# A transformer layer on eight cores: the quantised feed-forward as seven block products, with the weight sum, the weight factors, the residual loads and one rounding moved

## The chip, the cores and the metric

One Trainium2 chip, all 8 cores, each with 2048 of the 16384 tokens. No core sends another anything. Time is device microseconds of the slowest core.

## The reference

```python
x = L0_attn_x                       # (2, 8192, 2048) fp32
xn = layernorm(x)
# attention among the 16 heads of one token, head size 128 (rope is applied to q and k
# alike within a token, so that it drops out of their scores)
q, k, v = xn @ wq.T, xn @ wk.T, xn @ wv.T
attn = softmax(q . k / sqrt(128)) . v  @ wo.T
# quantised feed-forward
w_scale = max(mean(|weight|), 1e-6)
w_quant = clip(round(weight / w_scale), -1, 1)
x_quant = clip(round(xn * 127 / max|xn|), -127, 127)
ffn = (x_quant @ w_quant.T) * w_scale * max|xn| / 127
out = x + attn + ffn
```

## The kernel before

A core treats its tokens in two halves h of 1024, in ten stages (`STAGES`, line 33): queries, keys, values of half 0, then of half 1; attention output SO and feed-forward SF of half 0; the same of half 1. A stage has 32 groups: 16 output blocks `ob` of 128 rows, each with two token tiles `t` of 512. A group is 16 matmuls 128x128 by 128x512 bf16 (`project`, line 405) into one of four PSUM banks `mm[n % 4]`; it waits for the eviction of group n - 4. The attention itself runs in batches of 32 tokens between the groups of another stage (`ATT_STAGE`): half 0 beside the queries of half 1, half 1 beside SO of half 0. For each group there: `scores`, `turn` and `mix` on TensorE, `row_max`, `turned`, `row_scale` on VectorE, `exponent`, `mask_bank`, `mixed` on ScalarE, `norm` on GpSimd. `turn(s)` waits for the norm of batch s and for VectorE's copy of batch s - 1.

Every engine runs its own program in order, over the same list of groups; so an operation that waits holds all behind it.

The feed-forward weights pass three times: 32 pieces of 128x1024 are summed by magnitude (`abs_sum`: ten in the values of half 0, 22 in the queries of half 1), the scale comes out of one tiny matmul (`WS_AT`), then the 32 pieces are loaded again, made ternary (`quant_weight`, two VectorE operations) and stored to `wfq` (`ternary_store`, on SP's queue), to be loaded as bf16 units in SF (`f_load`). The projection weights are loaded with a cast from GpSimd's queue (`w_load`); W has five buffers.

In SO, beside the matmuls, the tokens of the residual are turned into SF's input, tile by tile: `xr_load` (SP), `centre_residual` (GpSimd), `quantise_tile` (VectorE: multiply, round by adding and taking away 1.5 * 2^23, clip to `XQ`). `o_out` adds the group's result to the residual tile. In half 0 there is a single buffer `tb[0]`, so centring s waits for the clip of s - 1; in half 1 two. The order on VectorE in group s of SO is: row_max(s+2), turned(s), quantise_tile(s-1), row_scale(s+2), o_out(s-1). On GpSimd: norm(s+2), centre_residual(s). The first token tile of SF waits for 31 quantised tiles, the second for 32.

In SF `ffn_out` scales a group out of PSUM, `add_y` (GpSimd) adds it to the tile, `out_store` (SP) stores it. The residual tiles of half 1 go to the same places; their loads follow all the stores of half 0 on SP's queue:

```python
            for s in range(NBATCH):
                xr_load(h, s)
                if s >= 24 and s % 2 == 0:
                    f_load(h, (s - 24) // 2)
```

Of the kernel before, what the change touches and what calls it, by code (L numbers as in the profile page):

```python
# [15 lines left out]
D = 2048  # L16
# [20 lines left out]

GROUPS = []
for _h, _st in STAGES:
    if (_h, _st) == (0, SQ):  # L40
        GROUPS += [(0, SQ, ob, t) for t in range(2) for ob in range(NW)]
        GROUPS += [(0, SQ, ob, t) for ob in range(NW, NOB) for t in range(2)]
    else:
        GROUPS += [(_h, _st, ob, t) for ob in range(NOB) for t in range(2)]
INDEX = {g: n for n, g in enumerate(GROUPS)}
NSTART = 2 * NW


def unit(h, st, ob):
    return STAGES.index((h, st)) * NOB + ob  # L50


def unit_done(u):
    h, st = STAGES[u // NOB]
    return max(INDEX[h, st, u % NOB, 0], INDEX[h, st, u % NOB, 1]) + 1
# [5 lines left out]


LOADS = []
_seen = {}
for _u in range(160):
    _key = (_u % NW, STAGES[_u // NOB][1] == SF)
# [6 lines left out]
for _n, (_h, _st, _ob, _t) in enumerate(GROUPS):  # L73
# [6 lines left out]
    if ON_ACT[-1]:  # L80
# [8 lines left out]
SUM_AT = [INDEX[0, SV, 6 + p, 0] for p in range(10)]  # L89
SUM_AT += [first(1, SQ) + s for s in range(22)]  # L90
WS_AT = first(1, SQ) + 23
QUANT_AT = [first(1, SQ) + 26 + k for k in range(6)]
QUANT_AT += [first(1, SK) + 2 * k for k in range(26)]
PIECES_AT = {}
for _p, _n in enumerate(SUM_AT + QUANT_AT):
    PIECES_AT[_n] = _p
XN_AT = {first(0, SK) + 8 + (i * 7) // 4: i for i in range(32)}
# [5 lines left out]
def build_nc():  # L103
# [8 lines left out]
    wfq_d = nc.dram_tensor("wfq", [NOB, 128, D], BF16, kind="Internal").ap()  # L112
# [35 lines left out]
    epsc = sb("epsc", [128, 1], F32)  # L148
    wsc = sb("wsc", [128, 4], F32)
# [19 lines left out]
    wqb = [BBb[:, 1024 * i:1024 * (i + 1)] for i in range(2)]  # L169
    yx = [G[:, 1792 + 512 * i:1792 + 512 * (i + 1)] for i in range(2)]  # L170
    tb = [G[:, 2816:3328], G[:, 0:512]]

# [23 lines left out]
    d_wq = [sem(f"d_wq{i}") for i in range(2)]  # L196
# [13 lines left out]
    v_ev = sem("v_ev")  # L210
    v_mx = sem("v_mx")
# [3 lines left out]
    v_xq = sem("v_xq")  # L215
    a_rs = sem("a_rs")
# [29 lines left out]
    def wf_buf(p):  # L246
        return (wf_early if p < 10 else wf_late)[p % 2]
# [16 lines left out]
    def sync_prog(e):  # L264
# [25 lines left out]
        def piece_load(p):  # L290
            if p == 10:
                e.wait_ge(v_wa, 10)
                e.wait_ge(v_xn, 32)
            elif 2 <= p < 34:
                e.wait_ge(v_wa, p - 1)
            elif p >= 34:
                e.wait_ge(v_wq, 2 * (p - 34) + 2)
            if p in (32, 33):
                e.wait_ge(v_wa, 33)
            e.dma_start(out=wf_buf(p),  # L300
                        in_=w_in[SF][p % 32 // 2, :, (p % 2) * 1024:(p % 2 + 1) * 1024]
                        ).then_inc(d_wf[p % 2], 16)

        def ternary_store(k):
            e.wait_ge(v_wq, 2 * k + 2)
            if k >= 2:
                e.wait_ge(d_wq[k % 2], 16 * (k // 2))
# [673 lines left out]
```

## Time and profile before

| | before |
|---|---|
| runs | 1217.37, 1243.97, 1316.13 us, median 1243.97 |
| the profiled execution | 1218.33 us, span 1216.8 us on its slowest core |
| spans of the cores | 1212.8 to 1216.8 us |
| granted TensorE clock, mean | 0.996 to 0.998 |
| busy, share of the span | TensorE 97%, VectorE 46%, GpSimd 29%, ScalarE 24% |
| DMA | 190.15 MB, mean 156 GB/s |
| HBM | read 230.85 MB, written 25.20 MB |
| chain that ended last | TensorE 92%, DMA 5% |

Stages by the timeline: queries of half 0 to 149 us, keys to 260, values to 370, queries of half 1 (with attention) to 510, keys to 620, values to 731, SO of half 0 (with attention) to 873, its SF to 984, SO of half 1 to 1101.6, its SF to 1212.

How to read it: busy time of TensorE is matmul time, and the matmuls are pipelined, so 97% says only that it seldom stands. Where it stands, and what it waits for, is read from the waits; the granted clock is 1.00 at 2.4 GHz and 0.50 at 1.2 GHz. A line is that of the kernel printed above.

### The profile page before, as it was taken

What the parts mean: (1) busy time and instruction counts of PE and PEld (TensorE: products, weight loads), DVE (VectorE), ACT (ScalarE), POOL (GpSimd) and SP (SyncE); (2) the same over time, 40 slices, a digit from 0 to 9 for tenths busy, and PEclk for the clock granted to TensorE, in tenths of its full rate; (3) what the DMA queues carried; (4) which work ended last, traced back from release to release, by engine and by line L of the source; (5) the groups of instructions that cost most, each with busy time, mean ns of one, the idle gap of its engine ahead of it and who ended that gap; (6) DMA issues with size and microseconds to landing.
All of it is one profiled execution on the core that took longest, in us unless ns stands there. A gap on an engine that the chain in (4) does not pass through costs nothing.

```text
span 1216.8 us, 18506 instructions; the slowest of 8 cores (1212.8 to 1216.8 us)
## 1 busy us (share of the span) xinstructions
PE 1177.2 (97%) x6208; PEld 569.6 (47%) x6300; DVE 563.7 (46%) x857; ACT 286.1 (24%) x810; POOL 348.4 (29%) x358
## 2 busy tenths in 40 slices
PE   3899999999999999999999999999999989999998
PEld 2444444444445555544444445555544434444443
DVE  4568412212436665644343316888622229873221
ACT  4655300000006666400000015555200000000000
POOL 0010012323223323101111105555433434432333
PEclk9999999999999999999999999999999999999999
DMA  9599655657987786899998864555454579543442
GB/s 246 123 220 240 114 106 119 123 120 150 189 180 180 180 181 138 180 217 202 185 201 180 161 121 104 110 135 131 105 178 159 140 181 233 84 124 121 163 149 78
DMA packets 64123, 190.15 MB, mean 156 GB/s; under 512 B 7584, under 2 KB 7712, under 8 KB 61984
## 3 DMA queue, kind: packets, MB, share of 16 engines
q0 software_dynamic: 18432, 67.12, 35.0%
q1 hardware_dynamic: 45600, 121.85, 32.6%
q8 instruction: 53, 0.87, 0.3%
q14 instruction: 38, 0.31, 0.1%
HBM read 230.85 MB, written 25.20 MB: 210 GB/s over the span
## 4 chain that ended last, share of the span: by engine, by line
PE 92%; DMA 5%; issue 1%; DVE 1%; SPq 1%; POOL 0%; POOLq 0%; DVEq 0%
PE mm L428 88%; DMA KV<-x 3%; PE tr L469 1%; PE av L482 1%; PE sc L453 1%; PE tr L472 1%; DMA G<-xr 1%; DMA BA<-wf 1%; DMA W<-wq 1%; SPq L268 0%; DVE G L655 0%; DVE G L672 0%; DVE BB L600 0%; DVE KV L619 0%; DVE BB L603 0%
## 5 line engine op out<-in xcount | busy, mean ns | idle before, releaser
L428 PE MATMUL mm<-R,W 128*128 128x512 bf16 x5029 | 1112.0, 380 | 11.7 <-DVE G L680 4.6
L428 PEld LDWEIGHTS mm<-R,W 128*128 128x128 bf16 x5120 | 498.2, 98 | 596.1 <-issue 11.3
L619 DVE CAST KV<-mm 128x512 bf16<-128x512 f32 x64 | 44.2, 691 | 246.6 <-PE mm L428 246.6
L792 ACT ACTIVATE KV<-mm 128x512 bf16<-128x512 f32 x64 | 38.2, 597 | 384.3 <-PE mm L428 384.3
L672 DVE SCALAR_TENSOR_TENSOR G<-mm,wsc,S 128x512 f32<-128x512 f32 x64 | 48.0, 750 | 171.1 <-PE mm L428 171.1
L812 ACT ACTIVATE G<-sc,nmax 128x128 bf16<-128x128 f32 x256 | 90.4, 365 | 110.4 <-DVE nmax L627 100.7
L884 POOL TENSOR_TENSOR G<-G,rsum 128x512 bf16<-128x512 bf16 x64 | 66.2, 1035 | 156.9 <-DVE rsum L636 156.9
L904 POOL TENSOR_TENSOR KV<-KV,G 128x512 f32<-128x512 f32 x60 | 75.9, 1266 | 119.9 <-DVE G L672 119.6
L898 POOL TENSOR_TENSOR G<-KV,BA 128x512 f32<-128x512 f32 x60 | 75.8, 1267 | 37.1 <-DVE R L660 19.1
L655 DVE TENSOR_TENSOR G<-G,BB 128x512 f32<-128x512 f32 x64 | 60.7, 948 | 28.9 <-POOL G L898 28.3
L870 POOL DMA_DIRECT2D W<-wv x32 | 24.3, 759 | 171.3 <-PE mm L428 167.5
L870 POOL DMA_DIRECT2D W<-wk x32 | 20.7, 646 | 164.6 <-PE mm L428 164.3
L627 DVE TENSOR_REDUCE nmax<-sc 128x4 f32<-128x512 f32 x64 | 44.1, 689 | 31.9 <-PE sc L453 31.7
L870 POOL DMA_DIRECT2D W<-wq x32 | 18.0, 562 | 131.2 <-PE mm L428 92.0
L812 ACT ACTIVATION_READ_ACCUMULATOR G<-sc,nmax 128x1 f32 x256 | 51.9, 203 | 0.0
L570 DVE TENSOR_TENSOR R<-G,BB 128x512 bf16<-128x512 f32 x32 | 25.5, 804 | 47.2 <-POOL G L877 47.2
L524 DVE BATCH_NORM_STATS2 stats<-KV 128x6 f32<-128x512 f32 x64 | 39.8, 677 | 11.1 <-DMA KV<-x 11.1
L643 DVE COPY G<-tr 128x1024 bf16<-128x1024 bf16 x64 | 43.6, 681 | 1.2 <-PE tr L472 1.1
L821 ACT ACTIVATE R<-av 128x512 bf16<-128x512 f32 x64 | 38.8, 606 | 13.6 <-PE av L482 13.6
L877 POOL TENSOR_TENSOR G<-G,BA 128x512 f32<-128x512 f32 x32 | 40.6, 1276 | 1.1 <-DMA G<-xr 0.5
L680 DVE TENSOR_TENSOR KV<-mm,KV 128x512 f32<-128x512 f32 x60 | 40.4, 673 | 0.2 <-issue 0.2
L798 ACT ACTIVATE sc<-maskn 128x512 f32<-128x512 bf16 x62 | 38.4, 619 | 0.6
(65 smaller groups left out, 564.5 us busy)
## 6 DMA issues: line engine op xcount, KB each, us to landing
G<-wf SPq DMA_DIRECT2D x37, 512.0 KB, 7.1
KV<-x SPq DMA_DIRECT2D x16, 1024.0 KB, 11.8
W<-wq POOLq DMA_DIRECT2D x32, 512.0 KB, 8.0
W<-wk POOLq DMA_DIRECT2D x32, 512.0 KB, 7.3
W<-wv POOLq DMA_DIRECT2D x32, 512.0 KB, 7.4
W<-wo POOLq DMA_DIRECT2D x32, 512.0 KB, 5.8
W<-wfq SPq DMA_DIRECT2D x32, 512.0 KB, 3.7
KV<-xr SPq DMA_DIRECT2D x60, 256.0 KB, 3.8
```

Of the source, the lines that this page charges most:

```text
L428: m = e.matmul(mm[n % 4][:], W[u % NW][:, c * 128:(c + 1) * 128], mov, start=(c == 0), stop=(c == KC - 1))
L619: e.tensor_copy(qk_out(h, stg_, ob, t), bank_view(n, stg_)).then_inc(v_ev, 1)
L627: e.tensor_reduce(nmax[:, n % 4, :], sc[b % 2][:].rearrange("p (j c) -> p j c", c=128), axis=AX.X, op=ALU.max, negate=True).then_inc(v_mx, 1)
L643: e.tensor_copy(ATV[b % 2], tr[:]).then_inc(v_tr, 1)
L655: e.tensor_tensor(buf, buf, BB[:, t * 512:(t + 1) * 512], ALU.mult).then_inc(v_dq, 1)
L672: e.scalar_tensor_tensor(tb[s % 2], mm[n % 4][:], wsc[:, 0:1], S[:, (s % 2) * 512:(s % 2 + 1) * 512], ALU.mult, ALU.mult).then_inc(v_ev, 1)
L812: m = e.activation(Abuf[b % 3][:, j * 128:(j + 1) * 128], sc[b % 2][:, j * 128:(j + 1) * 128], AF.Exp, bias=nmax[:, n % 4, j:j + 1], accum ...
L870: e.dma_start(out=W[u % NW][:], in_=w_in[stg_][u % NOB]).then_inc(d_w[u % NW], 16)
L877: e.tensor_tensor(xt[i % 2], xt[i % 2], BA[:, i // 16 * 512:i // 16 * 512 + 512], ALU.add).then_inc(g_xn, 1)
L884: e.tensor_tensor(A, A, rsum[:, n % 4, :].unsqueeze(2).to_broadcast([128, 4, 128]), ALU.mult).then_inc(g_norm, 1)
L898: e.tensor_tensor(tb[s % 2 if h else 0], y_tile(s), BA[:, (s % 2) * 512:(s % 2 + 1) * 512], ALU.add).then_inc(g_d, 1)
L904: e.tensor_tensor(y_tile(s), y_tile(s), tb[s % 2], ALU.add).then_inc(g_y, 1)
```

## The change

- SF computes each block of the product by Strassen's scheme: weights and tokens are split in 2x2 blocks (output blocks ob and ob + 8; the two halves of the contraction; the two token tiles), and seven products of 8 matmuls replace eight. The order `SEQ` gives 56 products per half. Three banks hold a block: product 2 is copied out (`keep_m2`, ScalarE), 4 adds onto it and is the tile y21, 7 adds on; 5, 3 and 6 share the second bank; 1 has the third. Integers up to 254 are exact in bf16.
- The weight factors: `quant_weight` makes the four quarters of a block in four buffers (`quad`, in BB and S), `factors` (GpSimd) forms the five sums, and seven pieces per block are stored (`quad_stores`, `finish_quad`). `QUANT_AT` spreads the 32 pieces over all three stages of half 1.
- The token factors: `differ` (GpSimd) forms two differences in place, from group 18 of SO on; `sum_tokens` and `sum_tokens_6` (VectorE) and `sum_tokens_7` (GpSimd) form three sums at the start of SF.
- All 32 pieces are summed in keys and values of half 0.
- Residual tiles 0 to 11 of half 1 are asked for between the stores of half 0.
- In half 1 `round_tile` (ScalarE, two operations) rounds; VectorE multiplies in `quantise_tile` and clips two groups later in `clip_tile`.
- The first product of SF waits for all 32 tiles and for the last four evictions; the first four groups of half 1's SO wait for the last block's additions.

```diff
+SEQ = [(b, m) for b in range(2) for m in (2, 5, 4, 3)]
+SEQ += [(b, m) for b in range(2) for m in (1, 7, 6)]
+SEQ += [(b, m) for b in range(2, 8) for m in (2, 5, 1, 4, 3, 7, 6)]
...
-SUM_AT = [INDEX[0, SV, 6 + p, 0] for p in range(10)]
-SUM_AT += [first(1, SQ) + s for s in range(22)]
-WS_AT = first(1, SQ) + 23
-QUANT_AT = [first(1, SQ) + 26 + k for k in range(6)]
-QUANT_AT += [first(1, SK) + 2 * k for k in range(26)]
+SUM_AT = [first(0, SK) + (15 * p) // 8 for p in range(32)]
+WS_AT = first(0, SK) + 61
+QUANT_AT = [first(1, SQ) + 1 + (11 * k) // 4 for k in range(32)]
...
+FACTOR_AT = {n + 1: k for k, n in enumerate(QUANT_AT)}
...
         for h in range(2):
             for s in range(NBATCH):
-                xr_load(h, s)
+                if h == 0 or s >= 12:
+                    xr_load(h, s)
                 if s >= 24 and s % 2 == 0:
                     f_load(h, (s - 24) // 2)
...
-            for s in range(NBATCH):
-                if s % 2 == 0 and s >= 2 and s // 2 + NW - 1 < NOB:
-                    f_load(h, s // 2 + NW - 1)
-                out_store(h, s)
+            for q, (b, m) in enumerate(SEQ):
+                if q % 2 == 0 and q >= 2 and q // 2 + NW - 1 < NPROD // 2:
+                    f_load(h, q // 2 + NW - 1)
+                if m in Y_AT:
+                    out_store(h, Y_AT[m](b))
+                if h == 0 and b >= 2 and m == 6:
+
+                    xr_load(1, 2 * (b - 2))
+                    xr_load(1, 2 * (b - 2) + 1)
...
+        def product(h, q):
...
+            if b < 2 and m in (1, 2, 5):
+
+                for g in range(4):
+                    e.wait_ge(v_ev, EVICTED[last(h, SO) - g])
+                e.wait_ge(a_exp, 2 * NBATCH)
+            if q == 0:
+                e.wait_ge(v_xq, (h + 1) * NBATCH)
...
+            elif m == 4:
+                e.wait_ge(a_c2, i + 1)
+                e.wait_ge(g_x34, 16 * (h + 1))
+            elif m == 3:
+                e.wait_ge(v_e, i + 1)
+                e.wait_ge(g_x34, 16 * (h + 1))
+            elif m == 7:
+                e.wait_ge(v_y[0], i + 1)
+                e.wait_ge(g_x7, 8 * (h + 1))
...
         def quant_weight(p):
             k = p - 32
+            j, b = k % 4, k // 4
             e.wait_ge(d_wf[p % 2], 16 * (p // 2 + 1))
-            if k >= 2:
-                e.wait_ge(d_wq[k % 2], 16 * (k // 2))
-            e.tensor_scalar(wqb[p % 2], wf_buf(p), wsc[:, 2:3], None,
+            if b >= 1:
+
+                e.wait_ge(d_q[j], 16 * b * (2 if j < 2 else 1))
...
+        def sum_tokens(h, k):
+
+            if k == 0:
+                e.wait_ge(v_xq, (h + 1) * NBATCH)
+                e.wait_ge(p_mm, last(0, SO) + 1 if h == 0 else last(0, SF) + 1)
+            c = slice(2 * k, 2 * k + 2)
+            xq = XQ[h][:].rearrange("p (i c n) -> p i c n", i=2, n=HALF)
+            e.tensor_tensor(XS[h][:, 0:4096].rearrange("p (c n) -> p c n", n=512)[:, c, :],
+                            xq[:, 0, c, 0:512], xq[:, 1, c, 512:1024], ALU.add
+                            ).then_inc(v_x1, 1)
...
+        def round_tile(s):
+
+            buf = tb[s % 2]
+            e.wait_ge(v_dq, 2 * NBATCH + s + 1)
+            e.activation(buf, buf, AF.Identity, bias=magic[:, 0:1]).then_inc(a_rd, 1)
+            e.wait_ge(a_rd, 2 * s + 1)
+            e.activation(buf, buf, AF.Identity, bias=magic[:, 1:2]).then_inc(a_rd, 1)
...
+        def factors(k):
...
+            else:
+                e.tensor_tensor(q21, q21, q11, ALU.subtract).then_inc(g_q, 1)
+                e.wait_ge(g_q, 5 * b + 3)
+                e.wait_ge(d_q[0], 16 * (2 * b + 1))
+                e.tensor_tensor(q11, q21, csum, ALU.add).then_inc(g_q, 1)
+                e.wait_ge(d_q[1], 16 * (2 * b + 1))
+                e.tensor_tensor(q22, q12, csum, ALU.add).then_inc(g_q, 1)
+
+        def differ(h, s):
+
+            e.wait_ge(v_xq, h * NBATCH + s + 1)
+            c = s // 2 - 8
+            if s % 2 == 0:
+                e.tensor_tensor(xblock(h, 1, 0, c), xblock(h, 1, 0, c), xblock(h, 0, 0, c),
+                                ALU.subtract).then_inc(g_x34, 1)
+            else:
+                e.tensor_tensor(xblock(h, 0, 1, c), xblock(h, 0, 1, c), xblock(h, 1, 1, c),
+                                ALU.subtract).then_inc(g_x34, 1)
...
             if stg_ == SO:
-                centre_residual(h, 2 * ob + t)
+                s = 2 * ob + t
+                centre_residual(h, s)
+                if s >= 18:
+                    differ(h, s - 2)
+                if s == NBATCH - 1:
+                    differ(h, s - 1)
+                    differ(h, s)
```

## Rows read from the trace of the kernel before

**Rows 1.** The chain of waits: start us, us, what.

```profile
1101.57 10.74 PE mm L428 x49
1112.36 10.74 PE mm L428 x49
```

**Rows 2.** Timeline, second half's attention output: start, us, engine, line, operation [idle before, releaser].

```profile
997.34 2.48 POOL L898 TENSOR_TENSOR G<-G,BA 128x512 f32<-128x512 f32 x2 [10.76 <-DMA G<-xr]
...
1002.18 10.20 PE L428 MATMUL mm<-R,W 128*128 128x512 bf16 x35 [4.63 <-DVE G L680]
```

**Rows 3.** Busy time by stretch: PE, PEld, DVE, ACT, POOL; then PEclk, DMA share, GB/s.

```profile
1002.20:1007.20 5.00, 5.00 (x12) 1.70 (x13) 4.58 (x7) 0.00 (x0) 2.42 (x3) 0.50 0.98 152
```

**Rows 4.** Timeline, one round of the first half's attention output.

```profile
859.83 0.17 DVE L636 RECIPROCAL rsum<-sums 128x4 f32<-128x4 f32 x1
...
860.14 1.04 POOL L884 TENSOR_TENSOR G<-G,rsum 128x512 bf16<-128x512 bf16 x1 [2.09 <-DVE rsum L636]
...
861.14 1.27 POOL L898 TENSOR_TENSOR G<-KV,BA 128x512 f32<-128x512 f32 x1
861.41 0.68 DVE L643 COPY G<-tr 128x1024 bf16<-128x1024 bf16 x1
...
862.51 0.69 DVE L655 TENSOR_TENSOR G<-G,BB 128x512 f32<-128x512 f32 x1 [0.42 <-POOL G L898]
...
864.19 0.17 DVE L636 RECIPROCAL rsum<-sums 128x4 f32<-128x4 f32 x1
...
864.59 0.39 PE L469 MATMUL tr<-ident_s,G 128*128 128x128 bf16 x4
```

**Rows 5.** Groups by line, shapes apart: busy us, mean ns | idle before.

```profile
L884 POOL TENSOR_TENSOR G<-G,rsum 128x512 bf16<-128x512 bf16 x64 | 66.2, 1035 | 156.9 <-DVE rsum L636 156.9
...
L680 DVE TENSOR_TENSOR KV<-mm,KV 128x512 f32<-128x512 f32 x60 | 40.4, 673 | 0.2 <-issue 0.2
...
L792 ACT ACTIVATE KV<-mm 128x512 bf16<-128x512 f32 x64 | 38.2, 597 | 384.3 <-PE mm L428 384.3
...
L603 DVE SCALAR_TENSOR_TENSOR BB<-G,wsc,BB 128x1024 bf16<-128x1024 f32 x16 | 20.6, 1284 | 1.7
```

**Rows 6.** Timeline, last groups of the second half's attention output.

```profile
1091.87 2.49 POOL L898 TENSOR_TENSOR G<-KV,BA 128x512 f32<-128x512 f32 x2 [4.31 <-DMA KV<-xr]
1093.24 1.67 DVE L655 TENSOR_TENSOR G<-G,BB 128x512 f32<-128x512 f32 x1 [1.21 <-POOL G L898]
...
1095.16 0.33 SPq L324 DMA_DIRECT2D KV<-xr  x1
...
1098.92 1.26 POOL L898 TENSOR_TENSOR G<-KV,BA 128x512 f32<-128x512 f32 x1 [4.56 <-DMA KV<-xr]
```

**Rows 7.** Timeline, end of the first half's attention output.

```profile
873.28 7.07 PE L428 MATMUL mm<-R,W 128*128 128x512 bf16 x32
...
875.09 0.68 DVE L680 TENSOR_TENSOR KV<-mm,KV 128x512 f32<-128x512 f32 x1
```

**Rows 8.** Busy time by stretch: values of half 0; feed-forward of half 0; keys of half 1.

```profile
260.00:370.00 110.00, 109.42 (x507) 50.13 (x516) 36.92 (x45) 10.46 (x23) 31.94 (x34) 1.00 0.80 163
925.00:955.00 30.00, 29.84 (x138) 13.62 (x139) 6.75 (x9) 0.00 (x0) 11.38 (x9) 1.00 0.50 164
520.00:610.00 90.00, 89.58 (x411) 40.79 (x418) 37.61 (x43) 7.76 (x13) 11.10 (x14) 1.00 0.95 203
```

**Rows 9.** DMA issues: out, in, engine, count, KB each, us to landing.

```profile
wfq<-BB SPq DMA_DIRECT2D x32, 256.0 KB, 6.3
```

**Rows 10.** Timeline, queries of the second half, a group with a quantised piece.

```profile
484.79 1.04 POOL L884 TENSOR_TENSOR G<-G,rsum 128x512 bf16<-128x512 bf16 x1 [3.28 <-DVE rsum L636]
...
487.48 0.74 DVE L600 TENSOR_SCALAR BB<-G,wsc 128x1024 bf16<-128x1024 f32 x1
...
490.92 0.68 DVE L643 COPY G<-tr 128x1024 bf16<-128x1024 bf16 x1
...
494.32 0.39 PE L469 MATMUL tr<-ident_s,G 128*128 128x128 bf16 x4
```

More of the change, by code:

```diff
@@ L42 @@
         GROUPS += [(0, SQ, ob, t) for ob in range(NW, NOB) for t in range(2)]
+    elif _st == SF:
+        GROUPS += [(_h, SF, q, 0) for q in range(NPROD)]
     else:
@@ L46, with last @@
 NSTART = 2 * NW
+AHEAD = 8
+UNITS = []
+BASE = {}
+for _h, _st in STAGES:
+    BASE[_h, _st] = len(UNITS)
+    UNITS += [(_h, _st, i) for i in range(NPROD // 2 if _st == SF else NOB)]
 def unit(h, st, ob):
-    return STAGES.index((h, st)) * NOB + ob
+    return BASE[h, st] + (ob // 2 if st == SF else ob)
+DONE = {}
+for _n, (_h, _st, _ob, _t) in enumerate(GROUPS):
+    DONE[unit(_h, _st, _ob)] = max(DONE.get(unit(_h, _st, _ob), 0), _n + 1)
 def unit_done(u):
-    h, st = STAGES[u // NOB]
-    return max(INDEX[h, st, u % NOB, 0], INDEX[h, st, u % NOB, 1]) + 1
+    return DONE[u]
 def first(h, st):
     return INDEX[h, st, 0, 0]
+def last(h, st):
+    return max(n for (gh, gs, _, _), n in INDEX.items() if (gh, gs) == (h, st))
 LOADS = []
 _seen = {}
-for _u in range(160):
-    _key = (_u % NW, STAGES[_u // NOB][1] == SF)
+for _u, (_h, _st, _i) in enumerate(UNITS):
+    _key = (_u % NW, _st == SF)
     _seen[_key] = _seen.get(_key, 0) + 1
@@ L195, in build_nc @@
     d_wf = [sem(f"d_wf{i}") for i in range(2)]
-    d_wq = [sem(f"d_wq{i}") for i in range(2)]
+    d_q = [sem(f"d_q{i}") for i in range(5)]
     d_xr = [sem(f"d_xr{i}") for i in range(4)]
@@ L210, in build_nc @@
     v_ev = sem("v_ev")
+    a_c2 = sem("a_c2")
+    v_e = sem("v_e")
+    v_f = sem("v_f")
+    v_y = [sem(f"v_y{i}") for i in range(4)]
+    v_g = sem("v_g")
+    v_x1 = sem("v_x1")
+    v_x6 = sem("v_x6")
+    v_t = sem("v_t")
+    g_q = sem("g_q")
+    g_x34 = sem("g_x34")
+    g_x7 = sem("g_x7")
     v_mx = sem("v_mx")
@@ L246, in wf_buf, with piece_src, xblock, xsum @@
     def wf_buf(p):
-        return (wf_early if p < 10 else wf_late)[p % 2]
+        return (wf_early if p < 32 else wf_late)[p % 2]
+    def piece_src(p):
+        if p < 32:
+            ob, part = p // 2, p % 2
+        else:
+            ob, part = QUAD[p % 4][0] + (p - 32) // 4, QUAD[p % 4][1]
+        return w_in[SF][ob, :, part * 1024:(part + 1) * 1024]
+    BANKS = [(mm[0], mm[1], mm[2]), (mm[3], sc[0], sc[1])]
+    XS = [R[1], R[2]]
+    def xblock(h, i, j, c):
+        at = (8 * i + c) * HALF + j * 512
+        return XQ[h][:, at:at + 512]
+    def xsum(h, k, c):
+        at = k * 4096 + c * 512
+        return XS[h][:, at:at + 512]
+    X1, X6, X7 = range(3)
+    stored, count = {}, [0] * 4
+    for h in range(2):
+        for s in Y_ORDER:
+            count[s % 4] += 1
+            stored[h, s] = count[s % 4]
     def qk_out(h, st, ob, t):
@@ L414, in project @@
                     e.wait_ge(v_xn, 16 * t + 16)
-            if stg_ == SF and ob == 0:
-                e.wait_ge(v_xq, h * NBATCH + 31 + t)
             if stg_ == SO and ob == 0:
                 e.wait_ge(a_av, h * NBATCH + 16 * (t + 1))
-            if n >= 4:
+            if (h, stg_) == (1, SO) and n - first(h, stg_) < 4:
+                for k in range(4):
+                    e.wait_ge(v_y[k], 8)
+                e.wait_ge(v_f, 8)
+            elif n >= 4:
                 e.wait_ge(evictor(n - 4), EVICTED[n - 4])
@@ L738, in vector_prog @@
                 s = 2 * ob + t
+                if h == 1 and s >= 2:
+                    clip_tile(h, s - 2)
                 if s >= 1:
```

310 lines of the change are left out of this document (237 added, 73 removed).

## The prediction, made before the changed kernel ran

> **What bounds the kernel now.** I read the cores' spans first (1212.8 to 1216.8 us, granted clock 0.996 to 0.998, so one core stands for all), then the chain of waits, the waits of TensorE, the timeline around each change of stage, and the busy time by stage. The chain is TensorE: 50 matmuls every 10.79 us, 0.2158 us each, semaphore waits between groups included [rows 1]. What it loses after the start-up is mostly one place. At the start of the second half's attention output the residual is asked for only after the stores; GpSimd gets it at 997.34, and TensorE stands still for 4.63 us until VectorE's first eviction frees a bank [rows 2]. The granted clock is then 0.50, 1.2 GHz, for 5 us [rows 3]: 2.5 us more.
>
> A second loop is invisible in the shares but as long as TensorE's. In the first half's attention output a group takes 4.35 us on TensorE (transposes 864.59 and the group before). The chain reciprocal, GpSimd norm, GpSimd centring, VectorE multiply, round, clip, reciprocal also closes on itself: 859.83 to 864.19, 4.36 us [rows 4]. Each link waits only for the one before. GpSimd's two idle microseconds per group lie inside this loop.
>
> **The change part by part.**
>
> *Fewer matmuls.* Per half 32 groups of 16 become 56 products of 8: 512 to 448. Over both halves 128 x 0.2158 = 27.6 us off TensorE's path. Inside the stage the bank waits hold: a product is 1.73 us, and what the third, fourth, sixth and seventh wait for is one ScalarE copy (0.60) or one VectorE operation on a bank (0.67), each one product or more earlier [rows 5]. GpSimd adds four tiles of 1.26 us [rows 6] per 12.1 us. No steady stall: 0.
>
> *Residual between stores.* Tiles 0 to 11 of the second half are there when the stage begins. This removes 4.6 us and the 2.5 us at the low clock: -7.1 us. First to be late then is the store of the last tiles, with two groups in hand.
>
> *GpSimd's differences in the first half's attention output.* From group 18 on, differ() follows centre_residual() at once. Its price is that of a bf16 128x512 operation of two inputs, 1.04 us [rows 5]. VectorE's multiply, also two SBUF inputs, is released by the same centring about 0.1 us later. Just this meeting is in the trace: two GpSimd operations back to back, 1091.87 to 1094.36, and the multiply released by the first recorded as 1.67 us, ending at 1094.91, 0.55 us after the second, where it takes 0.69 alone [rows 4, 6]. So I forecast that the multiply is held until differ() ends: centring ends 862.41, differ() would end 863.45, the multiply 864.00 in place of 863.20. That is 0.80 us per group, in a loop with no slack. The Trainium skill (SBUF — State Buffer, Who interferes with whom) says that a DVE instruction with two SBUF inputs contends with a GpSimd instruction that reads SBUF, whatever the type; by that rule the bf16 difference, of which no row shows a meeting, holds the multiply as the fp32 centring does, and the forecast stands.
>
> Fourteen differ() calls (groups 18 to 31) meet a multiply: 14 x 0.80 = 11.2 us on the last tile. TensorE has 2.5 us in hand against VectorE's copy (861.41 + 0.68 against the transpose at 864.59) [rows 4], so it falls behind by about 8.2 - 2.5 = 5.7 us inside the stage, and the rest appears at its end. There the new code makes the first product wait for all 32 tiles and for the last eviction, which a rotating bank hid before. That eviction ends at 875.77, and TensorE went on at 873.28 [rows 7]: 2.5 us even with no blocking. differ(30) starts as the last multiply ends and holds the clip: 0.8. Together 2.5 + 11.2 + 0.8 = 14.5 us, of which 8.8 is one idle stretch. A shorter idle of 4.6 us was followed by 5 us at 1.2 GHz, so 2.5 us more.
>
> *The same boundary in the second half.* The multiply isn't in such a loop there: the centring waits for a clip two tiles back, and TensorE's group of 3.45 us covers both. But the last residual tile is still asked for behind a weight load, at 1095.16, and is centred at 1098.92 to 1100.18 [rows 6]. Then differ() to 1101.2, multiply to 1101.8, ScalarE's two roundings (2 x 0.7) to 1103.2, clip to about 1103.7, eviction (0.67) to 1104.5; TensorE was there at 1101.57 [rows 1]. Cost 3.0 us. Before, VectorE rounded in one pass, and the first group did not wait for the last tile.
>
> *Other boundaries.* The second attention output waits for the last product's addition: 0.9. At the end, an addition of 0.67 and half a microsecond of blocking stand ahead of the old tail: 1.2. The four token sums (128x1024 bf16) stand ahead of the fifth product's addition. The nearest rows are a scalar_tensor_tensor of that size at 1.28 us [rows 5] and the copy from PSUM, 0.68 [rows 4]. Four of them with GpSimd's in between end 3.6 to 8 us into the stage, and product 3 needs the addition after them at 5.2. So 0 to 3.5 us per half; the first is hidden by the low clock, and I take 0.5. By the Trainium skill (VectorE: DVE Perf Modes, Mode 2×_1P) a tensor_tensor whose tensors are all 16-bit runs two elements a cycle; with the page's 0.96 GHz that is an estimate of 0.7 us a sum, and this term would be 0; at the 1.28 of the row it would be 1 or more.
>
> *Weight sum and factors.* The 32 sums move into keys and values of the first half, where VectorE is a third busy: 0. The pieces' loads raise the DMA share there from 0.80 to about 0.9, and the second half's keys ran at 0.95 with no TensorE wait [rows 8]: 0. The factors are the risk. On the fourth quarter of a quad GpSimd runs three 128x1024 operations (about 2 x 1.035 each) after its norm. Counted from a quantisation at 487.48, that norm ends at 484.79 + 1.04 + 2 x 4.35 = 494.5, the second operation at 498.7. Its store lands 6.3 us on [rows 9], at 505. The next quad's first quantisation, three groups on at 500.5, needs that buffer. VectorE is held 4.5 us, and TensorE has 2.7 in hand (copy ends 491.60, transpose 494.32) [rows 10]. This happens twice in the queries' stage: up to 2 x 1.8, more if landings are slower. The landing of 6.3 comes from a busier stretch; I take 2.5 for both (0 to 8). Later quads have three groups in hand: 0.
>
> *Sum.* Span 1216.8, time 1218.3 with what lies around it. 1218.3 - 27.6 - 7.1 = 1183.6; + 14.5 + 2.5 + 3.0 + 0.9 + 1.2 + 0.5 + 2.5 = 1208.7. The median shown, 1243.97, is of three runs between 1217.37 and 1316.13, and this execution is near their lowest; a median taken the same way could lie 2% above the sum.
>
> **The rivals.**
>
> *B, no holding.* differ() runs beside the multiply, or loses the race to it. For it: no row has a bf16 GpSimd operation against this multiply. Against it: the meeting at 1093.24. The first boundary then costs 2.5 and no low clock: 1183.6 + 2.5 + 3.0 + 0.9 + 1.2 + 0.5 + 2.5 = 1194, and 1190 if the factors are hidden.
>
> *C, the clock and the second boundary.* As forecast, but the 3.0 us idle of the second half also brings the low clock (2.5), the factors cost 8, the token sums 3.5 twice: 1208.7 + 2.5 + 5.5 + 6.5 = 1223. Still within 2%.
>
> *D, slower: the feed-forward weights arrive late.* A unit of 512 KB now serves 3.45 us, not 6.9. First half: 28 units, 32 stores, 12 residual tiles and the rows are some 29 MB, in 97 us 300 GB/s. The stage moved 164 GB/s at a DMA share of 0.50; the second half's keys 203 GB/s at 0.95, with casting loads [rows 8]. If 203 were the rate here, the stage would take 147 us in place of 97, and the second half's 23 MB 113 us: 1208.7 + 50 + 16 = 1275. It decides from about 240 GB/s down. For it: doubled loads in 2 KB pieces. Against it: 164 at 0.50 points to 330, and each load has eight products of time.
>
> *E, the change doesn't do what it says:* the residual still comes late, because GpSimd's first centring waits for all 32 additions. Four banks give 13.8 us and the centring needs 5, so I leave it 2 in 100: 1216.
>
> **How the numbers follow.** Forecast 0.50, B 0.27, C 0.13, D 0.08, E 0.02. The predicted time is 1209, its own range 1202 to 1215. For eight in ten the range takes in B and C, and the spread of the runs above the sum: 1189 to 1227. Faster by over 2% (what a measurement of this kernel can tell from no change) is below 1194: most of B and a little of the forecast, 0.28. Slower by over 2% is above 1243: D and a little of C, 0.10. Within 2%: 0.62.
>
> **What would show it.** Right: in the first half's attention output, the multiply at about 1.5 us from group 19 on and a group pace of 5.15; TensorE idle over 8 us before the first product and a granted clock of 0.50 after it; about 3 us idle before the second half's first product; no wait at the second attention output beyond 1 us; products at 1.73. Wrong: multiplies of 0.69 throughout (B), idle ended by a weight transfer inside the products (D), VectorE held by a factor's store for over 7 us in the queries (C). The forecast fails most cheaply if the loop has slack that I don't see, as every 0.1 us per group is 1.4 us.

## The result, and the profile after

The changed kernel takes 1212.53 us (median of six runs, 1210.18 to 1213.29), the kernel before 1217.81 beside it. The ratio is 0.996, 95% interval 0.9949 to 0.9971: some 5 us less, within 2%. The profiled execution took 1212.27 us. (The median of 1243.97 shown ahead of the prediction came from three runs, two of them disturbed; with more runs it is 1217.81.)

The spans of the cores are 1205.8 to 1210.6 us. Parts 1, 4 and 6 of the page, the last two in part:

```profile
PE 1153.0 (95%) x6084; PEld 557.3 (46%) x6172; DVE 620.1 (51%) x905; ACT 341.6 (28%) x890; POOL 488.6 (40%) x448
...
PE 84%; DMA 6%; DVE 4%; issue 3%; POOL 2%; SPq 1%; ACT 1%; DVEq 0%; POOLq 0%; ACTq 0%
...
W<-wfq SPq DMA_DIRECT2D x56, 512.0 KB, 4.8
```

TensorE's busy share fell from 97% to 95% on a shorter span, and its share of the chain from 92% to 84%: 27.6 us of matmuls are gone, and most of what they left is filled with waiting. TensorE's waits on the slowest core, 4 (what it waited for: us in total, times, longest):

```profile
PE mm L598 <- issue: 8.8, 1, 8.8
```

The next long one, before the second half's feed-forward, is listed with 4.6 us. On this core some matmul records are missing from the trace, the first of each feed-forward among them (shown below); the two waits were 8.4 and 4.4 us.

Core 4 of both kernels, stage by stage, from the timeline (us):

| stretch | before | after | difference |
|---|---|---|---|
| start to the third group | 50.7 | 51.2 | +0.5 |
| from there to the first scores, at the end of half 0's values | 311.0 | 315.0 | +4.0 |
| from there to the first scores of half 1 | 361.9 | 362.0 | 0 |
| first half's attention output, to the first product | 147.0 | 163.2 | +16.2 |
| from there to the end | 344.2 | 319.2 | -24.9 |
| span | 1214.8 | 1210.6 | -4.2 |

**The first half's attention output**, one round of the changed kernel (start, us, engine, line, operation, and in brackets the idle before it with its releaser); it answers to [rows 4]:

```profile
862.63 1.15 POOL L1202 TENSOR_TENSOR R<-R 128x512 bf16<-128x512 bf16 x1
...
862.78 1.55 DVE L834 TENSOR_TENSOR G<-G,BB 128x512 f32<-128x512 f32 x1 [0.74 <-POOL G L1172]
...
868.00 1.55 DVE L834 TENSOR_TENSOR G<-G,BB 128x512 f32<-128x512 f32 x1 [0.74 <-POOL G L1172]
```

The difference (line 1202) runs from 862.63 to 863.78, and the multiply, 0.69 us in [rows 4], now takes 1.55 and ends at 864.33, 0.55 after it. The round is 5.22 us instead of 4.36. At the end of the stage:

```profile
882.55 0.38 PE L655 MATMUL av<-G 128*128 128x128 bf16 x4 [0.36 <-DVE G L822]
...
886.71 1.55 DVE L834 TENSOR_TENSOR G<-G,BB 128x512 f32<-128x512 f32 x1 [0.91 <-POOL G L1172]
887.67 1.60 POOL L1202 TENSOR_TENSOR R<-R 128x512 bf16<-128x512 bf16 x1
888.37 1.19 DVE L840 TENSOR_SCALAR G<-G 128x512 f32<-128x512 f32 x1
...
890.01 0.68 DVE L916 TENSOR_TENSOR KV<-mm,KV 128x512 f32<-128x512 f32 x1
...
891.33 0.14 PEld L598 LDWEIGHTS mm<-R,W 128*128 128x128 bf16 x2 [8.57 <-issue]
891.74 5.44 PE L598 MATMUL mm<-R,W 128*128 128x512 bf16 x17 [8.81 <-issue]
```

TensorE has nothing to do from 882.93 to about 891.37: the multiply is held by the difference, and the rounding after it by the next one (1.19 us; alone it takes 0.43). The first matmul on record begins at 891.74, but its record isn't the product's first. The product's first two weight loads begin at 891.33, this core's trace has 4027 matmuls of line 554 where six of the eight cores have 4096, and on core 7, whose records are complete, the first matmul follows its weight load by 0.04 us:

```profile
890.38 0.68 DVE L916 TENSOR_TENSOR KV<-mm,KV 128x512 f32<-128x512 f32 x1
...
891.70 0.14 PEld L598 LDWEIGHTS mm<-R,W 128*128 128x128 bf16 x2 [8.57 <-issue]
891.74 1.87 PE L598 MATMUL mm<-R,W 128*128 128x512 bf16 x4 [8.43 <-DVE KV L916]
```

There 0.68 us pass between the last eviction and the first matmul, and on core 4, counted with the missing one, the same (890.69 to 891.37). At the second boundary of core 4 it is 0.78 (1105.48 to 1106.26). The tables here count from the first matmul so found. The granted clock after it, and after the second boundary (columns as in [rows 3]):

```profile
891.80:895.00 3.20, 3.20 (x8) 1.12 (x8) 3.20 (x4) 0.00 (x0) 2.92 (x2) 0.50 0.76 292
1106.47:1110.10 3.63, 3.63 (x10) 1.27 (x10) 3.63 (x4) 0.38 (x1) 3.24 (x3) 0.53 0.00 0
```

It is 0.50 from 891.37 to 895.0, 3.6 us, which costs 1.8; and from 1106.6 to 1110.0, 3.4 us, which costs 1.7.

**The second half's end**, which answers to [rows 6]:

```profile
1101.02 1.15 POOL L1205 TENSOR_TENSOR R<-R 128x512 bf16<-128x512 bf16 x1
1101.16 1.56 DVE L834 TENSOR_TENSOR G<-G,BB 128x512 f32<-128x512 f32 x1 [0.96 <-POOL G L1172]
...
1103.62 0.72 ACT L1070 ACTIVATE G<-G,magic 128x512 f32<-128x512 f32 x1
...
1104.79 0.69 DVE L916 TENSOR_TENSOR KV<-mm,KV 128x512 f32<-128x512 f32 x1
...
1106.47 6.81 PE L598 MATMUL mm<-R,W 128*128 128x512 bf16 x23 [4.62 <-DVE KV L916]
```

The multiply is held here too, ScalarE's two roundings follow, and TensorE stands for 4.4 us (4.62 by the records, without the missing first matmul). The 4.63 us of [rows 2] at the start of this stage are gone; 1.19 us are left there (line 907's addition).

**A stall that I had not foreseen** is in the keys of the first half:

```profile
141.80 0.43 SPq L373 DMA_DIRECT2D BB<-rows  x1
142.28 2.13 SPq L391 DMA_DIRECT2D G<-wf  x2
```

```profile
161.56 1.22 DVE L751 TENSOR_REDUCE S<-G 128x1 f32<-128x1024 f32 x1 [22.73 <-DMA G<-wf]
...
167.29 1.26 PE L554 MATMUL mm<-R,W 128*128 128x512 bf16 x4 [1.99 <-DVE KV L798]
```

Here stand SP's queue, then VectorE and TensorE. The first weight piece is asked for at 142.28, behind the loads of two rows, and lands at 161.5. VectorE stands 22.73 us at the first sum (line 751), its evictions behind it, and TensorE after them.

### The profile page after: what moved, and what is told of

It is laid out like the page before. It is cut to its first block, busy times and chain, and to the rows that moved or that the text cites. A ratio compares the mean times of both kernels' runs of the same rounds, so it can differ in the third digit from the quotient of the medians.

```text
span 1210.6 us, 19114 instructions; the slowest of 8 cores (1205.8 to 1210.6 us)
## 1 busy us (share of the span) xinstructions
PE 1153.0 (95%) x6084; PEld 557.3 (46%) x6172; DVE 620.1 (51%) x905; ACT 341.6 (28%) x890; POOL 488.6 (40%) x448
## 4 chain that ended last, share of the span: by engine, by line
PE 84%; DMA 6%; DVE 4%; issue 3%; POOL 2%; SPq 1%; ACT 1%; DVEq 0%; POOLq 0%; ACTq 0%
PE mm L554 64%; PE mm L598 12%; PE sc L598 4%; DMA KV<-x 3%; DMA G<-wf 2%; DVE G L834 2%; POOL G L1172 1%; PE tr L640 1%; PE sc L624 1%; PE av L655 1%; PE tr L643 1%; DMA W<-wq 1%; DVE G L840 1%; DMA KV<-xr 0%; DMA wfq<-BB 0%
## 5 line engine op out<-in xcount | busy, mean ns | idle before, releaser
L554 PE MATMUL mm<-R,W 128*128 128x512 bf16 x4027 | 891.4, 379 | 8.4 <-DVE KV L798 2.0
L554 PEld LDWEIGHTS mm<-R,W 128*128 128x128 bf16 x4096 | 397.6, 98 | 472.8 <-issue 8.3
L598 PE MATMUL mm<-R,W 128*128 128x512 bf16 x628 | 144.7, 385 | 14.0 <-issue 8.8
L598 PEld LDWEIGHTS mm<-R,W 128*128 128x128 bf16 x640 | 63.2, 99 | 91.2 <-issue 18.7
L834 DVE TENSOR_TENSOR G<-G,BB 128x512 f32<-128x512 f32 x64 | 69.3, 1082 | 48.0 <-POOL G L1172 47.2
L1081 ACT ACTIVATE G<-mm 128x512 f32<-128x512 f32 x16 | 9.6, 597 | 178.0 <-PE mm L598 178.0
L598 PE MATMUL sc<-R,W 128*128 128x512 bf16 x250 | 58.5, 379 | 0.3
L751 DVE TENSOR_REDUCE S<-G 128x1 f32<-128x1024 f32 x32 | 38.7, 1211 | 30.3 <-DMA G<-wf 30.3
L744 DVE TENSOR_TENSOR R<-G,BB 128x512 bf16<-128x512 f32 x32 | 25.2, 793 | 44.6 <-POOL G L1149 44.6
```

What stands on the lines that cost most here:

```text
L554: m = e.matmul(mm[n % 4][:], W[u % NW][:, c * 128:(c + 1) * 128], mov, start=(c == 0), stop=(c == KC - 1))
L598: r = e.matmul(bank[:], W[u % NW][:, at:at + 128], mov, start=(c == 0 and m in (1, 2, 5)), stop=(c == 7), skip_group_check=True)
L834: e.tensor_tensor(buf, buf, BB[:, t * 512:(t + 1) * 512], ALU.mult).then_inc(v_dq, 1)
```

## The experiments

All are edits of the changed kernel. Times are medians; a ratio is to the kernel before on the same chip, with its 95% interval. Each kernel's slowest core is the one shown unless another is named.

The time of the slowest core also holds two things that most of these edits don't touch: when a core begins its third group (49.3 to 54.7 us over these runs), and what it loses in the keys and values of the first half (0 to 7.5 us). So a second number stands beside the time: from the first scores to the end of the span, the mean of the eight cores in the profiled execution. For the changed kernel it is 845.3 us (its cores lie between 844.4 and 846.8), for the kernel before 852.4.

### Without the first half's differences

```diff
-                if s >= 18:
+                if h == 1 and s >= 18:
                     differ(h, s - 2)
-                if s == NBATCH - 1:
+                if h == 1 and s == NBATCH - 1:
```

The waits for them in that half go too, so its feed-forward is computed with wrong tokens.

> The changed kernel without GpSimd's 32 half-0 calls' worth of work: the 16 differences of the first half are left out (products 3, 4, 6 and 7 of that half then read the undiffered tokens, so its output is not the reference's). Theory A (each difference holds VectorE's multiply, and the multiply closes a loop with the norm and the centring): the multiply is 0.69 us again in groups 19 to 31 of the first half's attention output, the group pace 4.35, and the first product starts about 3.5 us after the last group in place of 8.8 us after a late one; the stage and its boundary shrink from 163.2 to about 150 us and the 1.7 us at the low clock go: about 1198 us in all. Theory B (what costs is that the first product waits for all 32 tiles and all evictions, with nothing slower before it): the idle before the first product stays over 6 us, about 1209 us.

Measured: 1202.44 us, ratio 0.9868 (0.985 to 0.9886), 10.1 us below the changed kernel. Timeline:

```profile
862.23 0.69 DVE L836 TENSOR_TENSOR G<-G,BB 128x512 f32<-128x512 f32 x1 [0.40 <-POOL G L1175]
...
866.58 0.69 DVE L836 TENSOR_TENSOR G<-G,BB 128x512 f32<-128x512 f32 x1 [0.41 <-POOL G L1175]
```

```profile
880.52 1.92 PE L600 MATMUL mm<-R,W 128*128 128x512 bf16 x7 [3.22 <-DVE KV L919]
```

The multiply is 0.69 again and the round 4.35. The idle before the first product is 3.2 us. So 16 operations of 1.15 us on an engine with idle time cost 10 us of the whole; from the first scores to the end the mean core takes 832.6 us, 12.7 less. Theory A holds in its mechanism; its time, 1198, was 4 us too low. The low clock that it let go stayed (0.50 from 882.0 to 885.0 on this core, after the 3.2 us idle), and this core had lost 4 us in the keys and values.

### The differences on VectorE

```diff
+            if (h, stg_) == (0, SO) and 2 * ob + t >= 18:
+                differ_v(2 * ob + t - 2)
             if stg_ == SO and 2 * ob + t >= 1:
                 quantise_tile(h, 2 * ob + t - 1)
```

`differ_v` is the same subtraction, issued by VectorE, in the first half only.

> The changed kernel with the first half's 16 differences on VectorE, each ahead of the multiply, where VectorE waits for the centring; same results. Theory A (what costs is the hold of the multiply for GpSimd's whole 1.15 us): a bf16 difference of 128x512 takes VectorE 0.45 to 0.7 us, it too has two SBUF inputs and is held until the centring ends, so the loop grows by 0.4 to 0.6 us a group in place of 0.86: pace 4.75 to 4.95, the lag on the last tile 6 to 8 us in place of 12, about 1207 us. Theory B (any work more between norm and multiply costs its full length, on either engine, and nothing is held): the difference runs beside the centring in VectorE's idle 0.4 us, pace 4.35 to 4.45, about 1199 us.

Measured: 1203.01 us, ratio 0.9874 (0.9851 to 0.9898); mean from the first scores 834.6 us. Timeline:

```profile
857.82 1.00 DVE L851 TENSOR_TENSOR R<-R 128x512 bf16<-128x512 bf16 x1
858.75 0.68 DVE L834 TENSOR_TENSOR G<-G,BB 128x512 f32<-128x512 f32 x1
...
863.20 0.68 DVE L834 TENSOR_TENSOR G<-G,BB 128x512 f32<-128x512 f32 x1
...
881.12 0.41 DVE L848 TENSOR_TENSOR R<-R 128x512 bf16<-128x512 bf16 x1
```

All the work is there, and nearly all the time is won. On VectorE a difference takes 0.41 us alone and 1.00 beside GpSimd's centring. That lies where VectorE would have waited for the centring anyway, so the round is 4.45 us and not 5.22. Neither theory holds as written: the difference is held, as A has it, but the round grows by no more than 0.1 us, as B has it.

### What holds the multiply: a fill and a copy in place of the difference

```diff
+            if h == 0:
+                to = xblock(0, 1, 0, c) if s % 2 == 0 else xblock(0, 0, 1, c)
+                e.memset(to, 1.0).then_inc(g_x34, 1)
+                return
```

and in the other kernel `e.tensor_copy(to, xblock(0, s % 2, s % 2, c))`. Each ran once.

> In the first half each of GpSimd's 16 differences is replaced by a fill of the same tile with ones: the same place in its program, the same waits, the same 128x512 bf16 written, but nothing read (so the first half's feed-forward is computed with wrong tokens). Theory L (VectorE's multiply is held because both engines want to read SBUF, and a write alone does not hold it): the multiply is 0.69 us beside the fills, the group pace 4.36, and the time that of the kernel without the differences, about 1203 (1202.4 there). Rival O (it is held by any GpSimd operation that runs at that moment): the multiply is recorded as longer by what is left of the fill, 0.9 to 1.5 us, and the pace lies between 4.6 and 5.2.

> As the run with the fills, but GpSimd copies a bf16 tile (one SBUF input) over the one that the difference would have changed: again the first half's feed-forward has wrong tokens. Theory L (an SBUF input of GpSimd's, of any number, excludes VectorE's two-input operation while it runs): the multiply ends about half a microsecond after the copy, as it does after the difference, so with a copy of 0.6 to 0.9 us it is recorded as 1.0 to 1.3, and the pace is 4.7 to 5.0; time about 1207. Rival T (only two-input operations on both sides meet): the multiply is 0.69 us and the time about 1203.

Measured: 1199.84 us with the fill, 1204.74 with the copy; means from the first scores 832.0 and 837.2 us. The timelines, the fill first:

```profile
858.17 0.52 POOL L1203 MEMSET R<- 128x512 bf16 x1
...
858.33 0.69 DVE L834 TENSOR_TENSOR G<-G,BB 128x512 f32<-128x512 f32 x1 [0.40 <-POOL G L1172]
```

```profile
857.83 0.61 POOL L1203 COPY R<-R 128x512 bf16<-128x512 bf16 x1
...
857.99 0.99 DVE L834 TENSOR_TENSOR G<-G,BB 128x512 f32<-128x512 f32 x1 [0.75 <-POOL G L1172]
```

The two stand at the same place and differ by 0.09 us in length. Beside the fill, which only writes, the multiply keeps its 0.69 us and the round its 4.36. Beside the copy it takes 0.99 and ends 0.54 us after the copy, and the round is 4.66 us (862.65 is the start of the next multiply). The number of inputs doesn't matter, nor does the type; that GpSimd reads at all does. The Trainium skill (SBUF — State Buffer, Who interferes with whom) says so: a VectorE instruction with two SBUF inputs contends with a GpSimd instruction that reads SBUF, and not with one that only writes it. Both halves of the rule are in these rows.

### Rounding on VectorE again in the second half

```diff
-            if h == 1:
-                return
             e.wait_ge(v_dq, 2 * n + 1)
             e.tensor_scalar(buf, buf, MAGIC, -MAGIC, ALU.add, ALU.add).then_inc(v_dq, 1)
```

with `round_tile` and the separate `clip_tile` calls taken out.

> The second half's rounding goes back from ScalarE to VectorE, with the clip right behind it; nothing else is changed. Theory A (at the second boundary the chain centring, multiply, ScalarE's two roundings, clip, last addition stands ahead of the first product; VectorE's one pass of 0.43 replaces 1.44 and two handovers): the idle before the first product falls from 4.6 to about 3.2 us on a core, so 1 to 1.5 us off the time, 1211; steady groups of that stage keep TensorE's pace of 3.45. Rival R (the rounding on ScalarE takes VectorE off a bound inside that stage): VectorE's evictions come late, TensorE waits in the groups, and the time rises by 1 us or more.

Measured: 1219.19 us, ratio 1.0005 (0.9995 to 1.0015), 6.7 us above the changed kernel; mean from the first scores 850.6 us, 5.2 more. My theory fell, and the rival holds in the main; only, TensorE stands at the boundary and not inside the groups:

```profile
1097.05 1.44 DVE L834 TENSOR_TENSOR G<-G,BB 128x512 f32<-128x512 f32 x1
1097.90 1.60 POOL L1190 TENSOR_TENSOR R<-R 128x512 bf16<-128x512 bf16 x1
1098.60 1.19 DVE L837 TENSOR_SCALAR G<-G 128x512 f32<-128x512 f32 x1
...
1100.84 1.45 DVE L834 TENSOR_TENSOR G<-G,BB 128x512 f32<-128x512 f32 x1
...
1112.18 2.29 PE L598 MATMUL mm<-R,W 128*128 128x512 bf16 x5 [9.64 <-DVE KV L911]
```

The multiply is held by the centring, then the rounding by the difference: 1.19 us where it takes 0.43 alone. The round closes in 3.79 us (1097.05 to 1100.84) where TensorE needs 3.45, VectorE falls 14 x 0.34 = 4.8 us behind, and the idle before the first product is 9.64 us, against 4.64 on the same core of the changed kernel. So beside GpSimd's differences the rounding is better off on ScalarE; the last run below has both on VectorE and doesn't show this lag.

### Weight pieces asked for earlier

```diff
         xt_load(1)
+        piece_load(0)
+        piece_load(1)
         store_cols(0)
...
         load_row(BB, RSTD, 1, d_BB)
-        piece_load(0)
-        piece_load(1)
```

> The changed kernel with one edit: the first two weight pieces are asked for ahead of the columns' stores and the two row loads, not behind them. Theory A (the first sum waits for a piece that queues behind two broadcast rows, and VectorE's eviction waits behind the sum): the 18 to 23 us wait of the first sum goes, TensorE's 2.0 us wait for an eviction in the first half's keys and the low clock after it go, 4.0 us on the cores that show them: about 1209 us, as the slowest core is one of them. Theory B (the loads there are late because the stage has too much to move, wherever the pieces stand): the third and fourth piece take the place of the first, TensorE still waits 1 to 2 us in this stage, and the time stays at 1212.

Measured: 1213.26 us, ratio 0.9956 (0.9939 to 0.9974): no gain in the time. Yet the stall is gone: from the third group to the first scores all eight cores take 311.15 us, where the changed kernel's take 311.1 to 315.2. The first two sums of core 7:

```profile
142.30 2.31 DVE L751 TENSOR_REDUCE S<-G 128x1 f32<-128x1024 f32 x2
...
162.75 1.22 DVE L751 TENSOR_REDUCE S<-G 128x1 f32<-128x1024 f32 x1 [3.40 <-DMA G<-wf]
```

The slowest core, 7, began its third group at 54.73, others between 49.7 and 52.9. In the changed kernel the cores that lost the 4 us had begun at 51.2 or earlier. Counted from its third group to its end, the longest core takes 1157.1 us where the changed kernel's takes 1159.6, and the mean is 1156.4 against 1158.0. So the mechanism is shown in its stage, and the forecast of 1209 failed: the late start of the slowest core hides what is won, and a core starts as late without this edit (54.64 us in the run with the fills). From the first scores on nothing changed (845.2).

### Finer waits for the first products

```diff
-                for g in range(4):
-                    e.wait_ge(v_ev, EVICTED[last(h, SO) - g])
-                e.wait_ge(a_exp, 2 * NBATCH)
+                if b == 0 or m == 2:
+                    g = {2: 0, 5: 1, 1: 2}[m] + 3 * b
+                    e.wait_ge(v_ev, EVICTED[last(h, SO) - 3 + g])
+                else:
+                    e.wait_ge(a_exp, 2 * NBATCH)
             if q == 0:
+                e.wait_ge(v_xq, h * NBATCH + 15)
+            if q == 1:
                 e.wait_ge(v_xq, (h + 1) * NBATCH)
```

> The changed kernel with finer waits ahead of a half's first products: each bank waits for the one eviction that used it, the first product for the 15 tiles up to the last it reads, the second for all 32. Theory A (VectorE's lateness is the loop's, and the waits only add one product and their own decoding, about 1 us): the first product runs 1.7 us inside the stall, the second starts with no more than 0.3 us after the last eviction; first half -2.7, second half -2.7 and there the idle falls below what was followed by the low clock, -1.7: about 1206 us. Theory B (the coarse waits make the stall): the idle before products is below 1.5 us in both halves, about 1196 us.

Measured: 1212.64 us, ratio 0.995 (0.9933 to 0.9967), no gain in the time; mean from the first scores 842.4 us, 2.9 less. On core 3:

```profile
888.30 0.38 PE L659 MATMUL av<-G 128*128 128x128 bf16 x4 [0.36 <-DVE G L826]
...
888.64 1.89 PE L602 MATMUL mm<-R,W 128*128 128x512 bf16 x8
...
895.98 4.42 PE L602 MATMUL mm<-R,W 128*128 128x512 bf16 x10 [5.45 <-DVE R L853]
```

The first product starts 0.34 us after the start of the last mix, but the second needs the last tile and stands for 5.45 us, where the changed kernel's first stood for 8.4. In the second half 1.94 us are left of 4.4 on this core, but then a later product waits 2.64 us for VectorE's addition (line 888), which stands behind the four token sums. So the cover works, by some 3 us, and part of it comes back as another wait. In the profiled execution core 3 hides it, the slowest: it took 318.6 us from its third group to the first scores, 7.5 more than the fastest core. What is late is the tile; the banks were not the limit, and theory B is out. Theory A's idle of the first half came, its 1206 did not.

### Together

Put together: differences of the first half on VectorE, the second half's last three behind the last centring, pieces first, VectorE rounding in both halves, and product 2 of two blocks at the head of the order, as it needs only the first quarter of the tokens:

```diff
-SEQ = [(b, m) for b in range(2) for m in (2, 5, 4, 3)]
+SEQ = [(0, 2), (1, 2), (0, 5), (0, 4), (0, 3), (1, 5), (1, 4), (1, 3)]
...
-    BANKS = [(mm[0], mm[1], mm[2]), (mm[3], sc[0], sc[1])]
+    BANKS = [(mm[0], mm[1], mm[2]), (sc[0], mm[3], sc[1])]
```

> Parts put together: the first half's differences on VectorE; the second half's last three after the last centring; the first two weight pieces asked for ahead of the statistics' stores; VectorE rounds in both halves; and the feed-forward begins with product 2 of two blocks, which need only the first quarter of the tokens and two free banks (mm0 and sc0), each with its own waits. If the four terms add up: 1203.0 for the first, 3 to 5 us less at the first boundary (idle 4.8 there, of which two products cover 3.45, and less low clock), 3 less at the second (idle 4.6), and 0 to 4 for the pieces: about 1196, range 1192 to 1200. If the two boundaries give nothing back, because the third product has to wait for the last clip all the same and the low clock follows a broken idle too: 1201 to 1203.

Measured: 1201.71 us, ratio 0.9862 (0.9844 to 0.9879), 1.3 us below the version with only the first part, which the two intervals don't tell apart; the mean from the first scores is the same, 834.6 us. The forecast of 1196 failed. The two boundaries on core 7:

```profile
876.17 3.61 PE L602 MATMUL mm<-R,W 128*128 128x512 bf16 x16 [0.24 <-DVE R L858]
882.47 5.23 PE L602 MATMUL mm<-R,W 128*128 128x512 bf16 x16 [2.68 <-DVE G L893]
```

```profile
1096.49 5.73 PE L602 MATMUL mm<-R,W 128*128 128x512 bf16 x16 [5.07 <-DVE R L858]
```

At the first the idle is 0.24 us, as two products cover 3.45. But two products later TensorE stands for 2.68 us: its next product waits for an addition (line 893) that stands behind the four token sums on VectorE. In the changed kernel the idle and the low clock had hidden those sums. At the second 5.07 us are left behind the same two products: the 3.79 us round of the run above, here with rounding on VectorE and differences on GpSimd. So one more version, with the second half's differences on VectorE too:

```diff
-                if h == 1 and 18 <= s < 30:
-                    differ(h, s - 2)
...
+            if stg_ == SO and 2 * ob + t >= 18:
+                differ_v(h, 2 * ob + t - 2)
```

> As the combined version, but the second half's differences are VectorE's too, so GpSimd does nothing but the centring in that stage. Theory L (GpSimd's reading holds VectorE's multiply and its rounding there: 1.45 and 1.19 us in place of 0.69 and 0.43, group 3.79 us where TensorE has 3.45): the multiply and the rounding are 0.7 and 0.43 us, VectorE needs about 3 us a group, the lag of 14 x 0.34 = 4.8 us at the end of the stage is gone, and the idle at the second boundary falls from 5.1 to under 1 us; with the low clock that followed it about 6 us less than the combined version: 1195, range 1191 to 1198. Rival W (VectorE's own work is the bound: it has taken over both the rounding and the differences): the idle stays at 4 to 5 us and the time at 1200 to 1203.

Measured: 1196.88 us (1196.09 to 1199.1), ratio 0.983 (0.9814 to 0.9847); mean from the first scores 829.5 us. The forecast, 1195 in 1191 to 1198, holds, and theory L with it. Timeline of the second boundary on core 2:

```profile
1086.23 0.69 DVE L838 TENSOR_TENSOR G<-G,BB 128x512 f32<-128x512 f32 x1
1087.02 0.43 DVE L841 TENSOR_SCALAR G<-G 128x512 f32<-128x512 f32 x1
...
1088.87 1.89 PE L602 MATMUL mm<-R,W 128*128 128x512 bf16 x8
...
1090.59 1.89 PE L602 MATMUL sc<-R,W 128*128 128x512 bf16 x8
...
1092.32 1.89 PE L602 MATMUL mm<-R,W 128*128 128x512 bf16 x8
...
1097.56 3.61 PE L602 MATMUL mm<-R,W 128*128 128x512 bf16 x16 [1.63 <-DVE G L893]
```

No idle at the boundary, the products 1.73 us apart, VectorE's multiply at 0.69 and its rounding at 0.43 in this round (in others one operation of VectorE's takes 1.2 to 1.5 us beside the centring, which a round of 3.45 has room for); the mean granted clock is 0.996 to 0.999 on all cores. What is left is the wait behind the token sums: 2.68 us in the first half and 1.2 to 2.3 in the second, on every core. And three cores wait once, for 2.2 to 3.0 us, for a feed-forward weight unit, the kind of wait that rival D was about. This version is faster than both kernels, 15.6 us below the changed one and some 21 us below the one before.

## Why the prediction was right, and where it was wrong

The time, 1212.5, lies in the forecast's own range of 1202 to 1215, and its mechanism is the one at work. Several terms were off, in both directions. Core 4 against the terms:

| term | predicted | measured |
|---|---|---|
| matmuls | -27.6 | products 1.73 us apart, no steady stall |
| residual stall and its low clock | -7.1 | -7.7 (5.2 + 2.5) |
| first boundary | +14.5 | +16.2 |
| low clock after it | +2.5 | +1.8 (3.6 us at 0.50) |
| second boundary | +3.0 | +4.4, and +1.7 of low clock |
| second attention output, tail | +0.9, +1.2 | +1.2, +1.0 |
| token sums | +0.5 | 0 |
| factors in the queries | +2.5 | +0.8 |
| weight sums in keys and values | 0 | +4.0 |

The terms that lie behind the first product agree with the last stretch of the table above: -27.6 - 7.7 + 1.2 + 1.8 + 4.4 + 1.7 + 1.0 is -25.2, and that stretch became 24.9 us shorter.

**Held multiply: right.** The case without the differences, the one with them on VectorE and the pair of fill and copy show it from four sides, against rival B. The difference took 1.15 us, not the 1.04 of the norm, so a group costs 0.86 where the prediction has "0.80 us per group". Over fourteen groups that is 0.8 us of the 1.7 too few; most of the rest is the 0.68 us between the last eviction and the first matmul, a term I didn't have. The split was off as well: TensorE lost 7.7 us inside the stage, not the 5.7 of "8.2 - 2.5", as twelve held multiplies (12 x 0.86 - 2.5 is 7.8) stand ahead of the last copy that it waits for. And the last difference but one held the rounding (0.76 us), not the clip.

**"The same boundary in the second half": mis-sized.** The chain named is the right one, but "then differ() to 1101.2, multiply to 1101.8" lets the multiply go free, although the first boundary's own rule holds it: it ended at 1102.72. With the 0.78 us ahead of the first matmul, which the chain leaves out too, that is 4.4 instead of 3.0. The low clock after it, which I gave to rival C, came: 3.4 us at 0.50.

**"The 32 sums move into keys and values of the first half [...] 0": wrong.** I compared averages of a stage, 0.80 against 0.95 of DMA. What decided was the start: where the first piece stands on SP's queue, and that VectorE waits for it with evictions behind. The run with the pieces first took it away.

**Factors: mis-sized.** VectorE was held once by a factor's store, for 2.52 us, where "VectorE is held 4.5 us" stood, and TensorE lost 0.8:

```profile
478.74 0.75 DVE L779 TENSOR_SCALAR BB<-G,wsc 128x1024 bf16<-128x1024 f32 x1 [2.52 <-DMA wfq<-BB]
```

A store took 4.8 us to land (the DMA issues have 4.8 for this kind), not the 6.3 of [rows 9]. The term also left out that the kernel before lost 0.7 us of TensorE in this stage to its own weight sum, now gone: net 0.

**Token sums.** They took 1.26 us each (5.04 for four), the far end of the range, but they ran while the products were at half speed, and nothing waited. Where the boundary got shorter (the finer waits and the last two versions), they are waited for. Their length is GpSimd's doing: it read SBUF during all four. In the run with the differences on VectorE, GpSimd rests during the first sum and is released by it, and there the shortest of the eight sums is 0.68 us (the count, then ns: shortest, median, longest):

```profile
L869 DVE TENSOR_TENSOR R<-R x8: 678/1480/1634, 881.8 to 1099.5; 128x1024 bf16<-128x1024 bf16 x8
```

That agrees with the 0.7 us that the prediction estimated from the Trainium skill (VectorE: DVE Perf Modes, Mode 2×_1P).

**Rivals.** B is out by the multiply of 1.55 us. D is out for this kernel: products 1.73 us apart, and a unit of 512 KB landed in 4.8 us. E is out: the stall at the second attention output is 1.19 us. C was right in one of its three parts, the low clock after the second boundary.

The sum, 1208.7, is 3.6 below the profiled 1212.3. The misses above add up to about +4.6 (keys 4.0, first boundary 1.7 less 0.7 of clock, second 3.1 with its clock, the two small ones 0.1, token sums and factors -3.0, the residual's stall -0.6); against that, the slowest core of before, on which the sum was built, had begun its third group at 52.4, and the one of after at 51.2. So it came out near because terms too small and terms too large nearly cancelled.

## What to carry to other kernels

Before an operation goes to GpSimd "because it is idle", look at what VectorE runs in those microseconds: here each operation with two SBUF inputs was held until GpSimd had done reading, and in a loop that closes through both engines that is paid again in every round (0.86 us). Here VectorE did the same subtraction itself for a fraction of the price. Where a stage's first work needs the last tile of the stage before, put work ahead that needs only its first tiles, and then look what the shorter stall no longer hides (here the token sums). And a piece of work moved to another stage is to be costed at its first instance, by its place on the queue, not by the stage's average load.

## What the runs showed of the hardware

- A fill of GpSimd's leaves VectorE's multiply at 0.69 us; a copy of nearly the same length, 0.61 us, makes it 0.99.
- The holding reaches operations of one SBUF input too: VectorE's fp32 rounding took 1.19 us in place of 0.43 beside a difference. It goes both ways: that difference took 1.60 in place of 1.15 while the multiply before it was not yet done.
- 0.68 us passed between the last eviction and the first matmul at the first boundary on core 7, where TensorE's program has seven semaphore waits ahead of it; in the kernel before, a matmul with fewer waits ahead began 0.15 us after its eviction (1000.15 to 1000.30, core 4, second attention output). That the number of waits causes it was not tried by itself.
- The same idle of 2.68 us behind the token sums was followed by a lower granted clock on some cores and not on others: in the last version 0.70 on the mean from 881.16 to 884.50 on core 2, where the next 16 matmuls took 5.30 us, and 1.00 on core 0, where they took 3.61.
- The cores start apart: the third group begins between 49.3 and 54.7 us over the runs, and a gain of 4 us that not every core has can vanish in that.
